# Root in front of the first attention stream on VectorE, slot norms of the last block on ScalarE, GpSimd and TensorE

### Which function is being tuned?

```python
def _layernorm(x, axis=-1, eps=1e-05):
    m = jnp.mean(x, axis=axis, keepdims=True)
    v = jnp.var(x, axis=axis, keepdims=True)
    return (x - m) / jnp.sqrt(v + eps)
...
x = x + jnp.tanh(g_ffn[0]) * _L0_ffn_ref(_layernorm(x), ...)
x = x + jnp.tanh(g_xattn[1]) * _L1_xattn_ref(_layernorm(x), ctx, ctx)    # first stream, "A"
...
x = x + jnp.tanh(g_ffn[2]) * _L2_ffn_ref(_layernorm(x), ...)             # in two halves of tokens
x = x + jnp.tanh(g_xattn[3]) * _L3_xattn_ref(_layernorm(x), ctx, ctx)    # stream "C"
x = x + jnp.tanh(g_ffn[3]) * _L3_ffn_ref(_layernorm(x), ...)
# in _L3_ffn_ref:
mu_n = mu / max(sqrt(sum(mu * mu, axis=0)), 1e-12)       # mu: 256 x 16 x 128 (columns, experts, slots)
logits = einsum('bnd,des->bnes', x_n, mu_n)
```

### What was edited?

The eight-tile root in front of stream A is worked out on VectorE, by bit shift and two refinement steps (`rsqrt`, nine small operations), and GpSimd's root for it is gone. For the slot norms, ScalarE copies the sums out of the bank after the first half's squares; GpSimd takes maximum, power and three parts ahead of the root that `l2_round_hidden` asks for; TensorE turns and spreads the first two pieces ahead of `l2_last(0)` and the other two behind it; ScalarE copies each spread piece into a tile that held the squares (two ahead of the first half's second quantisation, two ahead of the second half's centring); and GpSimd multiplies `mun` by the copies inside stream C, between two roots of slot 0. TensorE enters stream C when the pieces are copied, and waits for the scaled `mun` only at the first `logits`.

```diff
 # TensorE
                 if n == 0:                       # logits(b, n)
+                    pe.wait_ge(S("mu_normed"), 4)
                     pe.wait_ge(S("l3f_xT"), b + 1)
...
                 else:                            # spread_slots(ch)
-                    pe.wait_ge(S("mu_normed"), ch)
+                    pe.wait_ge(S("mu_spread_out"), ch)
...
             slot_products()
+            turn_slot_parts()
+            spread_slots(0)
+            spread_slots(1)
             l2_last(0)
-            turn_slot_parts()
-            for ch in range(4):
-                spread_slots(ch)
+            spread_slots(2)
+            spread_slots(3)
             pe.wait_ge(S("ffn_out"), 2 * T0)
-            pe.wait_ge(S("mu_normed"), 4)
+            pe.wait_ge(S("mu_spread_out"), 4)
 
             attention("C")
 # ScalarE
             for i in range(T0):
                 l2_square(0, i)
+            act.wait_ge(S("mu_products"), 1)
+            copy(cmx[:, :], bank[7][:, 0:SE]).then_inc(S("mu_sums"), 1)
+            act.wait_ge(S("mu_partsT_ps"), 1)
+            copy(cmT[:, :], bankb[7][0:96, 0:P]).then_inc(S("mu_partsT"), 1)
+
+            def spread_out(ch):
+
+                act.wait_ge(S("mu_spread"), ch + 1)
+                copy(mu2[1][:, ch * 512:(ch + 1) * 512], bank[7][:, :]).then_inc(S("mu_spread_out"), 1)
+
+            spread_out(0)
+            spread_out(1)
             for i in range(T0):
                 l2_second_quantised(0, i)
             for i in range(T0):
                 l2_hidden_turned(0, i)
             l2_normed(1)
-            act.wait_ge(S("mu_partsT_ps"), 1)
-            copy(cmT[:, :], bankb[7][0:96, 0:P]).then_inc(S("mu_partsT"), 1)
+            spread_out(2)
+            spread_out(3)
             l2_centred(1)
 # VectorE
                 t = slice(tiles[0], tiles[-1] + 1)     # stats_of
-                ask(ts(vex[:, t], mvx[:, t, 1], scale ** -2, 1e-5 * scale ** -2, ALU.mult, ALU.add))
-                root_made()
+                var = ts(vex[:, t], mvx[:, t, 1], scale ** -2, 1e-5 * scale ** -2, ALU.mult, ALU.add)
+                if len(tiles) > T0:
+                    step(var)
+                    rsqrt(step, rsx[:, t], vex[:, t])
+                else:
+                    ask(var)
+                    root_made()
...
             l2_norm(1)
-            slot_norms()
             l2_add(0)
...
             l2_mean_scale()
-            for ch in range(4):
-                scale_slots(ch)
             l2_round_inputs(1)
 # GpSimd
             step = Steps(pool, S("pool_step_b"))
-            root(rsx[:, :], vex[:, :])
             step(G.memset(qst[:, :, :], 0.0))
...
+            def scale_slots(ch):
+
+                pool.wait_ge(S("mu_spread_out"), ch + 1)
+                m = mun[:, :, ch * 512:(ch + 1) * 512]
+                pool.sem_inc(once("went_on"), 1)
+                G.tensor_tensor(m, m, mu2[1][:, ch * 512:(ch + 1) * 512].unsqueeze(1).broadcast_to([P, DC, 512]), ALU.mult)\
+                    .then_inc(S("mu_normed"), 1)
...
                     if stream == "C" and sl == 0:
                         root(rs[:, :], ve[:, :])
+                        for ch in range(4):
+                            scale_slots(ch)
                         root(rs[:, :], ve[:, :])
...
             pool.sem_inc(S("mu_squares"), 1)
             root(rs[:, :], ve[:, :])
+            pool.wait_ge(S("mu_sums"), 1)
+            step(G.tensor_scalar(cmx[:, :], cmx[:, :], 1e-24, None, ALU.max))
+            step(G.tensor_tensor(rbc[:, 0:SE], cmx[:, :], power[:, 0:1].broadcast_to([P, SE]), ALU.pow))
+            step(G.tensor_copy(mst[:, 0, 0, 0:SE], rbc[:, 0:SE]))
+            step(G.tensor_tensor(cmr[:, :], rbc[:, 0:SE], mst[:, 0, 0, 0:SE], ALU.subtract))
+            step(G.tensor_copy(mst[:, 0, 1, 0:SE], cmr[:, :]))
+            step(G.tensor_tensor(mst[:, 0, 2, 0:SE], cmr[:, :], mst[:, 0, 1, 0:SE], ALU.subtract))
+            pool.sem_inc(S("mu_parts"), 1)
             root(rs[:, :], ve[:, :])
             pool.wait_ge(S("ffn_down"), T0 * HALVES)
-            pool.wait_ge(S("mu_products"), 1)
...
-            root(rbc[:, 0:SE], cmx[:, :])
             root(rsx[:, 0:T0], vex[:, 0:T0])
```

More of the change, by code:

```diff
@@ L151 @@
      "mod_ps", "modT", "mh", "ffn_up", "ffn_silu", "ffn_gu", "ffn_down", "ffn_out", "mu_squares", "mu_products",
-     "mu_parts", "mu_partsT_ps", "mu_partsT", "mu_spread", "mu_normed", "l3f_xl", "l3f_rs", "l3f_xT_ps", "l3f_xT",
+     "mu_sums", "mu_parts", "mu_partsT_ps", "mu_partsT", "mu_spread", "mu_spread_out", "mu_normed", "l3f_xl", "l3f_rs", "l3f_xT_ps", "l3f_xT",
      "logits_ps", "logits_out", "logits_max", "row_parts", "row_partsT_ps", "row_partsT", "row_max_all", "row_max_read",
@@ L2605, in add_down @@
                     op0=ALU.mult, op1=ALU.add).then_inc(S("ffn_out"), 1)
[L2607 to L2619, removed]
             tiles = range(T0)
```

### What did one profiled run look like?

One profiled execution on the slowest core, in us unless ns is written; L12 is line 12 of the kernel. 1 busy time (PEld: TensorE's weight loads), 2 busy tenths in 40 slices (PEclk: granted clock), 3 DMA queues, 4 the chain that ended last, 5 costly groups with the idle time before them and its releaser, 6 DMA issues.

```text
span 1183.9 us, 18816 instructions
## 1 busy us (share of the span) xinstructions
PE 1016.2 (86%) x6667; PEld 676.7 (57%) x6669; DVE 698.9 (59%) x1430; ACT 525.0 (44%) x883; POOL 338.3 (29%) x647
## 2 busy tenths in 40 slices
PE   7499999999999687888988899974637978999998
PEld 4478888888887333333456558662314434657566
DVE  5864445445446378677565442685795755773753
ACT  3332222222243577665545541434663643554643
POOL 5133443433431646434343200333223100000000
PEclk9599999999999779988999989976677988999999
DMA  6301121121350000000000200020000000000000
GB/s 146 65 23 45 40 50 43 41 52 40 115 174 1 1 2 3 2 2 3 2 3 3 104 23 1 1 54 1 2 2 2 3 2 0 1 10 1 9 10 9
DMA packets 63068, 32.26 MB, mean 27 GB/s; under 512 B 47697, under 2 KB 61665, under 8 KB 62737
## 3 DMA queue, kind: packets, MB, share of 16 engines
q1 hardware_dynamic: 62992, 31.27, 10.0%
HBM read 29.81 MB, written 1.05 MB: 26 GB/s over the span
## 4 chain that ended last, share of the span: by engine, by line
PE 68%; DVE 16%; issue 4%; ACT 4%; POOL 3%; DMA 0%; POOLq 0%; DVEq 0%; ACTq 0%
PE bank L803 17%; PE bank L829 8%; PE bank L938 4%; PE bank L1227 3%; PE bank L1421 3%; PE bank L1156 3%; PE bank L1053 3%; PE bank L1021 2%; PE bank L983 2%; PE bank L1207 2%; DVE mx L2428 2%; PE bank L1260 1%; DVE mxc L2428 1%; PE bank L1037 1%; PE bank L1243 1%
## 5 line engine op out<-in xcount | busy, mean ns | idle before, releaser
L2428 DVE TENSOR_REDUCE mx<-bank 128x2 f32<-128x512 f32 (+1 forms) x176 | 117.9, 689 | 73.7 <-PE bank L1156 37.6
L1831 ACT ACTIVATE prob<-bank 128x512 f32<-128x512 f32 x176 | 103.0, 597 | 82.3 <-PE bank L1207 55.1
L1599 ACT ACTIVATE hhi<-hh 128x512 fp32r<-128x512 f32 x72 | 45.6, 634 | 156.4 <-DVE hh L2266 144.0
L2262 DVE TENSOR_TENSOR hu<-bank,sg 128x512 f32<-128x512 f32 x64 | 44.3, 692 | 92.7 <-PE bank L803 92.7
L803 PE MATMUL bank<-xh,wh 128*128 128x512 f32 x288 | 91.3, 398 | 0.3 <-DVE hh L2266 0.3
L803 PE MATMUL bank<-xlo,wh 128*128 128x512 f32 x288 | 90.8, 397 | 0.0
L803 PE MATMUL bank<-xh,wl 128*128 128x512 f32 x288 | 90.7, 396 | 0.0
L2254 DVE TENSOR_TENSOR hlo<-hh,hhi 128x512 fp32r<-128x512 f32 x72 | 57.1, 794 | 50.4 <-ACT hhi L1599 50.4
L2873 POOL TENSOR_TENSOR wl<-wraw,wh 128x512 fp32r<-128x512 f32 x72 | 81.2, 1128 | 13.0 <-POOL wh L2870 13.0
L2841 POOL TENSOR_TENSOR rs<-ve,power 128x4 f32<-128x4 f32 x16 | 19.6, 1228 | 213.6 <-DVE ve L2308 74.5
L1677 ACT ACTIVATE sg<-bank 128x512 f32<-128x512 f32 x72 | 43.2, 600 | 64.2 <-PE bank L803 64.2
(11 more groups left out here) (456 smaller groups left out, 2260.6 us busy)
## 6 DMA issues: line engine op xcount, KB each, us to landing
wraw<-in_L_ffn_wg_dram SPq DMA_DIRECT2D x64, 64.0 KB, 2.3
wraw<-in_L_ffn_wu_dram SPq DMA_DIRECT2D x64, 64.0 KB, 2.4
wraw<-in_L_ffn_wd_dram SPq DMA_DIRECT2D x32, 128.0 KB, 2.4
l_raw<-in_L_ffn_w_dram SPq DMA_DIRECT2D x2, 1024.0 KB, 7.2
mun<-in_L_ffn_mu_dram SPq DMA_DIRECT2D x1, 2048.0 KB, 7.7
xs<-in_x_dram SPq DMA_DIRECT2D x2, 512.0 KB, 4.4
w1s<-in_L_ffn_W_dram SPq DMA_DIRECT2D x2, 512.0 KB, 8.1
stage<-in_L_ffn_W_in_base_dram SPq DMA_DIRECT2D x1, 1024.0 KB, 8.2
```

The source lines that it names most:

```text
L1599: return act.activation(dst, src, ACT.Copy, scale=scale)
L1831: act.activation(t.prob[k][:, :], bank[3 + n % 2][:, :], ACT.Exp).then_inc(S("probs"), 1)
L2262: tt(hu[k % 2][:, :], bank[4 + (n + 1) % 4][:, :], sg[k % 2][:, :], ALU.mult).then_inc(once("up_used"), 1)
L2428: V.reduce_max(out_, bank[n % 3][:, :].rearrange("p (h t) -> p h t", h=heads), AX, negate=True)\
```

### How fast was the old version?

| | us |
|---|---|
| median of three runs (1187.84 to 1190.53) | 1189.42 |
| the profiled execution's own time | 1185.68 |
| its span, first to last instruction | 1183.9 |
| TensorE busy, matmuls | 1016.2 |
| VectorE busy | 698.9 |
| ScalarE busy | 525.0 |
| GpSimd busy | 338.3 |

### Did it help?

Faster: a run takes 0.56% less time than it did.

The changed kernel takes 1180.99 us (median of 6 runs, 1178.12 to 1187.17) against 1189.93 us before (6 runs beside it, 1185.34 to 1190.53); the ratio is 0.9944, with a 95% interval of 0.9916 to 0.9972. That is some 6.7 us less.

What follows compares the result with a forecast made beforehand. The prediction took the start of stream A to be bound by a chain of waits through GpSimd. Its terms, -7.5 + 1 - 6 + 7 = -5.5 us, gave about 1183.5 us, range 1176 to 1190.

Steps and rivals of the forecast that it cites:

- The first queries come 7.8 us earlier: Start of stream A: without the root, GpSimd's clearing and first keys fall into idle time; queries start near 393.5, 7.5 us counted.
- VectorE's root takes as long as the wait for GpSimd: Ahead of stream A: VectorE's nine small steps for the root should take about as long as its wait for GpSimd.
- The slot norms' root delays the first half's rounding: Block 2: GpSimd's slot root and parts, near 4 us, delay the rounding; VectorE later saves some 4 us; net 1 us lost.
- The scalings leave VectorE's path: Entry of stream C: four scalings of 1.22 us each leave VectorE's path, 7 us, centring keeps 1: 6 us gained.
- They return as 7 us in `l2_shift`: Beside VectorE's two long `l2_shift` passes: GpSimd's four scaling passes exclude VectorE, holding it up 7 to 9 us, 7 counted.
- The way to a slower kernel: Early clearing holds up VectorE's last expert steps, stream A gains only 2 us, scalings cost 9 us: near 1191.5 us.

### Why was the prediction right?

The kernel went from 1189.93 to 1180.99 us, where 1183.5 us was predicted. The main cause of the gain is GpSimd's order at the start of stream A. Its root stood ahead of its clearing and first keys, so 10 us of work that needed nothing waited for VectorE's variance, and the first queries' parts came 12.4 us after that variance instead of 4.5 us. With that root moved to VectorE, alone, the kernel took 1179.59 us against 1189.67 us; with the root left on GpSimd but placed behind that work, 1179.31 us. The other half of the change, the slot norms, took 1192.92 us alone, 3 to 4 us more than before. Point by point:

- *The first queries come 7.8 us earlier, of which 7.5 stay.* The mechanism was right: 401.33 became 392.98, 7.9 us after taking off the 0.5 us by which the profiles differed before. (The prediction put VectorE's variance at 389.32, which is the start of GpSimd's root; it was ready at 389.14. The sum does not hang on it.) In this pair of profiles stream A gave 10.8 us in all, but only the 7.9 us came back in every run: from the variance to the first half's `l2_shift`, the three profiled kernels that kept GpSimd's old order took 388.5, 384.7 and 391.7 us, and the four with the early queries 377.7, 381.8, 377.8 and 378.0 us. So a single pair can be off by some 3 us either way. Some 2.4 us of the 10.8 came between the first queries and the first maxima, where TensorE ran its first transposes and scores at a granted clock of 1.00 instead of 0.50; the first eight transposes took 0.62 us where they had taken 1.03 us. The change does not bring this in every execution: with the root alone moved to VectorE and the same gap of 1.05 us ahead of the queries, a profiled execution had 0.50 from the first transposes on and took about as long for this stretch as the kernel before (17.1 and 17.2 us). Filling TensorE's gap in the kernel before with extra matmuls did not bring it either, as the clock fell 1.7 us after the first queries' transposes had begun.
- *VectorE's root takes as long as the wait for GpSimd.* Right: 2.0 us from variance to the next step, either way.
- *The slot norms' root delays the first half's rounding by near 4 us, and this is given back but for 1 us.* The delay was 3.7 us, and 3.8 us came back: net nothing.
- *The scalings leave VectorE's path for 6 us.* Right: 6.1 us, up to the inputs' rounding.
- *They return as 7 us in `l2_shift`.* The mechanism was right and the size short. VectorE's eight steps took 18.1 us instead of 9.7, 8.4 us more, since GpSimd's pass over 2 x 512 columns took 2.36 us and was let in between VectorE's steps. With those passes moved to slots where VectorE reduces out of PSUM, the eight steps fell back to 9.7 us and the kernel took 1171.21 us instead of 1180.99 us. A further 1.4 us were lost ahead of that, between the inputs' rounding and the hidden rows' statistics, 0.9 us of it in TensorE's up projection, which took 6.2 us at a granted clock of 0.55 instead of 5.3 us at 0.74; I had no term for it.
- *The way to a slower kernel: the early clearing holds up VectorE's last expert steps.* It did hold some up: a scaling of 128x2048 took 2.60 us beside the clearing, where the same step had taken 1.28 us. But the variance came no later than before (388.51 against 388.97), so nothing of this lay on the path.

The prediction's sum was -5.5 us, and the terms measured in the traces are -10.8, nothing, -6.1 and +9.8, besides the 0.5 us from before the change: -7.7 us in the profiles, -6.7 us by the ratio. Two terms were each off by 3 us in the profiles, and their errors cancelled for the most part. The slot norms' share is the firmest: from the first half's `l2_shift` to the second half's largest hidden value, the four profiled kernels with the old slot norms took 97.0 to 97.1 us, the two with the new ones 100.6 us, and the one with GpSimd's multiplications in later slots 92.1 us. That is a loss of 3.5 us where 2 us were forecast. So the causes were forecast, but that the total came within 3 us is partly luck.

### What carries over to other kernels?

An engine's list is served in order: a short step that waits for another engine belongs behind all work that waits for nothing, and moving one line there gave as much as moving the step to another engine. Work taken off a busy engine is only gained if in its new place it does not shut the old engine out of SBUF: before moving a pass over SBUF to GpSimd, look at what VectorE does at that moment, and prefer a stretch in which VectorE reads PSUM. Here that choice of slot decided between losing and gaining: against 1179.59 us with the root alone moved, the kernel took 1180.99 us with GpSimd's passes beside `l2_shift` and 1171.21 us with them in later slots.

### What did the runs show of the hardware?

- GpSimd's and VectorE's operations with two operands in SBUF ran in turns: four multiplications and eight steps, alone 9.4 and 9.7 us, were spread over 18.1 us together, while under such a multiplication a reduction out of PSUM took its usual 0.69 us and a product with one operand in PSUM its usual 0.49 us. The Trainium skill, "SBUF — State Buffer", section "Who interferes with whom", describes the ports these two engines share as an exclusive lock, and says that a VectorE instruction with at most one SBUF input, outside the fast modes that use two ports, does not contend; this case's traces agree with both.
- A memset of GpSimd, which reads nothing, also held up VectorE's plain copies and scalings: a copy of 64x127 took 1.47 us beside GpSimd's clearing and 0.22 us without it, and the first scaling of the rounded rows took 4.04 us beside the 3.51 us clearing of `kTc`, where the same step of the second half, with no clearing beside it, took 0.75 us.
- TensorE's clock fell to half at different moments of nearly the same work: 5.7 us after the first queries' transposes in the changed kernel, ahead of them with the root alone moved, after the same idle time of 1.05 us, and 1.7 us after them with the gap filled. The stretch from the first queries' parts to the first maxima took 14.8, 17.1 and 16.7 us accordingly. What set the moment was not settled; how much of the spread between executions is the clock's was not measured.
